# Keeping the node rows of a four-layer GNN in two PSUM banks behind the edge loop

## What was changed

The old rows enter PSUM banks 2 and 3 as matmuls with the identity before the output product of layer 1, which accumulates onto them; its scale moves into the copies of the transposed messages. Statistics and centring read the banks. The bias of layer 2 and the term `h` (as `diag(rstd) @ hn`) are added by matmuls, and the down blocks of layer 2 and the output of layer 3 accumulate into the same banks. Columns stay in plane order, weights and biases are reordered on their way in, and the last copies put the columns back. The high halves of the first four weight blocks of layer 2 are made by ScalarE behind its last edge chunk, the low halves of the first two by GpSimd. The up blocks use banks 1, 4, 5, 6 in place of 1, 2, 4, 5.

```diff
@@ sync: output
-            for g in range(2):
-                half = slice(g * 256, g * 256 + 256)
-                sp.wait_ge(out_ready[g], 1)
-                sp.dma_start(out_d[:, half], un[:, half]).then_inc(out_sent, 16)
+            sp.wait_ge(out_ready[0], 1)
+            sp.dma_start(out_d[:, 0:128], un[:, 0:128]).then_inc(out_sent, 16)
+            sp.wait_ge(out_ready[0], 2)
+            sp.wait_ge(out_ready[1], 1)
+            sp.dma_start(out_d[:, 128:512], un[:, 128:512]).then_inc(out_sent, 16)
@@ gpsimd, behind the edge loop
+            for j in range(2):
+                pool.wait_ge(l2w2_rounded, j + 1)
+                pool.tensor_tensor(l2w2_lo[:, j, :], l2w2[:, j, :], l2w2_hi[j][:, :],
+                                   ALU.subtract).then_inc(l2w2_pool, 1)
             root(5)
-            pool.wait_ge(rst_ready, 2)
-            pool.tensor_tensor(xs[:, :], xs[:, :], brow[:, 2, :], ALU.add).then_inc(hb2_ready, 1)
-            pool.wait_ge(rstd_ready, 5)
-            pool.tensor_scalar(un[:, :], hn[:, :], rstd[:, :], None, ALU.mult).then_inc(hb2_ready, 1)
-            pool.wait_ge(hb2_ready, 2)
-            pool.tensor_tensor(xs[:, :], xs[:, :], un[:, :], ALU.add).then_inc(hb2_ready, 1)
@@ scalar, behind the edge loop
+            act.wait_ge(in_l2w2, 16)
+            for n in range(4):
+                act.activation(l2w2_hi[n][:, :], l2w2[:, n, :], ACT.Copy).then_inc(l2w2_rounded, 1)
             act.wait_ge(bd_done, 1)
...
+            act.wait_ge(adjT_mm, 1)
+            act.activation(cnt_ds[:, :], P[7][:, 0:128], ACT.Copy).then_inc(adjT_ready, 1)
+            act.wait_ge(rstd_ready, 5)
+            act.activation(diag[:, :], ident[:, :], ACT.Copy, scale=rstd[:, :]).then_inc(diag_ready, 1)
@@ scalar, output
-            act.activation(un[:, 256:512], P[6][:, 0:256], ACT.Copy).then_inc(out_ready[1], 1)
+            act.activation(un[:, 128:512].rearrange("p (u m) -> p m u", m=3)[:, 1:3, :],
+                           P[3][:, 0:256].rearrange("p (m u) -> p m u", m=2), ACT.Copy).then_inc(out_ready[1], 1)
@@ vector
-            for n in range(5):
-                if n < 4:
-                    dve.wait_ge(l1_mm, n + 1)
-                    dve.scalar_tensor_tensor(out=plane[n], in0=P[2 + n][:, 0:128], scalar=final, in1=plane[n],
-                                             op0=ALU.mult, op1=ALU.add).then_inc(l1_done, 1)
-                if n >= 1:
-                    dve.wait_ge(l1_done, n)
-                    dve.bn_stats(stats[:, n - 1, :], plane[n - 1]).then_inc(dve_chain, 1)
...
-            relu_center(4)
+            def center_planes(made, before):
+                for g in range(2):
+                    dve.wait_ge(made, before + g + 1)
+                    dve.bn_stats(stats[:, g, :], P[2 + g][:, 0:256]).then_inc(dve_chain, 1)
...
+                stat(2)
+                for g in range(2):
+                    dve.tensor_scalar(hn[:, g * 256:g * 256 + 256], P[2 + g][:, 0:256], mv[:, 0:1], 0.0,
+                                      ALU.subtract, ALU.max).then_inc(h_ready, 1)
+            center_planes(l1_mm, 0)
...
-            for j in range(2):
-                link(dve.tensor_copy(l2w2_hi[j][:, :], l2w2[:, j, :]))
+            for j in (2, 3):
+                dve.wait_ge(l2w2_rounded, j + 1)
                 split_l2w2(j)
...
-            residual(3, 6, down2_mm, 2)
-            relu_center(2)
+            center_planes(down2_mm, 0)
...
-            dve.tensor_copy(un[:, 0:256], P[5][:, 0:256]).then_inc(out_ready[0], 1)
+            dve.tensor_copy(un[:, 0:128], P[2][:, 0:128]).then_inc(out_ready[0], 1)
+            dve.tensor_copy(un[:, 128:512:3], P[2][:, 128:256]).then_inc(out_ready[0], 1)
@@ tensor, behind the edge loop
+            x_planes = [xs[:, 0:128]] + [xs[:, 128 + m:512:3] for m in range(3)]
+            for n in range(4):
+                pe.matmul(plane(n), ident[:, :], x_planes[n], start=n % 2 == 0, stop=False, skip_group_check=True)
...
-            keep_clock(10)
+            keep_clock(6)
+            pe.transpose(P[7][:, 0:128], adj[:, :], ident[:, :]).then_inc(adjT_mm, 1)
             pe.wait_ge(h_ready, 6)
+            for g in range(2):
+                pe.matmul(P[2 + g][:, 0:256], ident[:, :], brow[:, 2, g * 256:g * 256 + 256], start=False, stop=False,
+                          skip_group_check=True)
+            pe.wait_ge(h_ready, 7)
             for j in range(DB):
                 last = pe.matmul(P[j // 2][:, j % 2 * 128:(j % 2 + 1) * 128], hn[:, j * 128:(j + 1) * 128],
                                  cnt_n[:, :], start=True, stop=True)
...
-            pe.transpose(P[7][:, 0:128], adj[:, :], ident[:, :]).then_inc(adjT_mm, 1)
+            pe.wait_ge(diag_ready, 1)
+            for g in range(2):
+                pe.matmul(P[2 + g][:, 0:256], diag[:, :], hn[:, g * 256:g * 256 + 256], start=False, stop=False,
+                          skip_group_check=True)
...
-            keep_clock(4)
-            pe.wait_ge(res_ready, 4)
+            keep_clock(8)
             for g in range(2):
-                pe.matmul(P[5 + g][:, 0:256], ident[:, :], xs[:, g * 256:g * 256 + 256], start=True, stop=False,
-                          skip_group_check=True)
-            keep_clock(2)
-            pe.wait_ge(h_ready, 7)
-            transposes(blocks(hn), 4, two_banks, hT_ready)
+                pe.wait_ge(h_ready, 8 + g)
+                transposes(blocks(hn)[2 * g:2 * g + 2], 2, two_banks[2 * g:2 * g + 2], hT_ready)
```

More of the change, by code:

```diff
@@ L38 @@
 LAG = 3
+L1_SCALE = (2 * MUL) ** -0.5 / AVG_NEIGH
 FEAT_ROWS = 32 * (SB - 1) + 2 * RB
@@ L167, in gnn_stack @@
         cnt_n = sb("cnt_n", [128, 128], f32)
+        diag = at("diag", o_tpw + 14 * chunk_bytes, [128, 128], f32)
         eps1 = sb("eps1", [128, 1], f32)
@@ L235, in gnn_stack @@
             sem("msg_dve"), sem("msgT_mm"), sem("msgT_dve"), sem("msgT_act"))
-        bd_done, l1_mm, l1_done = sem("bd_done"), sem("l1_mm"), sem("l1_done")
-        rst_mm, rst_ready, hb2_ready = sem("rst_mm"), sem("rst_ready"), sem("hb2_ready")
+        bd_done, l1_mm = sem("bd_done"), sem("l1_mm")
+        rst_mm, rst_ready, diag_ready, l2w2_pool = sem("rst_mm"), sem("rst_ready"), sem("diag_ready"), sem("l2w2_pool")
         up2_mm, up2_act, up2_lo, l2w2_rounded, l2w2_split, down2_step, down2_mm = (
@@ L530, in _ @@
             rounded(EC - 1, UNROLL - 1)
+            act.wait_ge(in_l2w2, 16)
+            for n in range(4):
+                act.activation(l2w2_hi[n][:, :], l2w2[:, n, :], ACT.Copy).then_inc(l2w2_rounded, 1)
             act.wait_ge(bd_done, 1)
-            act.activation(msgT[:, 4:7, :], P[7][:, 0:384], ACT.Copy).then_inc(msgT_act, 1)
-            act.activation(msgT[:, 7, :], P[7][:, 384:512], ACT.Copy, scale=3.0 ** -0.5).then_inc(msgT_act, 1)
+            act.activation(msgT[:, 4:7, :], P[7][:, 0:384], ACT.Copy, scale=L1_SCALE).then_inc(msgT_act, 1)
+            act.activation(msgT[:, 7, :], P[7][:, 384:512], ACT.Copy, scale=3.0 ** -0.5 * L1_SCALE).then_inc(msgT_act, 1)
+            act.wait_ge(adjT_mm, 1)
+            act.activation(cnt_ds[:, :], P[7][:, 0:128], ACT.Copy).then_inc(adjT_ready, 1)
+            act.wait_ge(rstd_ready, 5)
+            act.activation(diag[:, :], ident[:, :], ACT.Copy, scale=rstd[:, :]).then_inc(diag_ready, 1)
             act.wait_ge(rst_mm, 2)
             act.activation(hT[:, 2:4, :], P[1][:, 0:256], ACT.Copy).then_inc(rst_ready, 1)
-            act.wait_ge(adjT_mm, 1)
-            act.activation(cnt_ds[:, :], P[7][:, 0:128], ACT.Copy).then_inc(adjT_ready, 1)
-            act.wait_ge(in_l2w2, 16)
             for j in range(F2B):
@@ L545, in _ @@
                 for h in (hid2, hid2_hi):
-                    last = act.activation(h[j % 4][:, :], P[(1, 2, 4, 5)[j % 4]][:, 0:128], ACT.Relu,
+                    last = act.activation(h[j % 4][:, :], P[(1, 4, 5, 6)[j % 4]][:, 0:128], ACT.Relu,
                                           bias=cols[:, C_L2B1 + j:C_L2B1 + j + 1])
@@ L549, in _ @@
                 n = j + 2
[L550 to L553, removed]
+                if 4 <= n < F2B:
+                    act.wait_ge(down2_step, n - 3)
+                    if n < 6:
+                        act.wait_ge(l2w2_pool, n - 3)
+                    else:
+                        act.wait_ge(l2w2_split, n - 5)
                     act.activation(l2w2_hi[n % 4][:, :], l2w2[:, n, :], ACT.Copy).then_inc(l2w2_rounded, 1)
-            act.wait_ge(hT_ready, 4)
+            act.wait_ge(hT_ready, 5)
             act.activation(hT[:, 2:4, :], P[1][:, 0:256], ACT.Copy).then_inc(hT_act, 1)
             act.wait_ge(out_mm, 2)
-            act.activation(un[:, 256:512], P[6][:, 0:256], ACT.Copy).then_inc(out_ready[1], 1)
+            act.activation(un[:, 128:512].rearrange("p (u m) -> p m u", m=3)[:, 1:3, :],
+                           P[3][:, 0:256].rearrange("p (m u) -> p m u", m=2), ACT.Copy).then_inc(out_ready[1], 1)
         @block.vector
@@ L781, in _ @@
             dve.wait_ge(msgT_mm, 1)
```

(93 more changed lines are left out.)

## The program it belongs to

```python
h = relu(layernorm(x));  x = x + L0(h)            # attention and an MLP
h = relu(layernorm(x));  x = x + L1(h)            # messages over 4,096 edges
#   in L1: msg = segment_sum(m0, m1);  out = (msg0 @ W_out0, msg1 @ W_out1) / sqrt(256) / 10
h = relu(layernorm(x));  x = x + L2(h)
#   L2: rst = (1 + eps) * h + segment_sum(h[src], dst)
#       relu(rst @ W1 + b1) @ W2 + b2 + h         # 512 -> 1024 -> 512
h = relu(layernorm(x));  x = x + L3(h)
#   L3: z = relu(h @ W1 + b1) @ W2 + b2;  z + segment_sum(z[dst], src)   # 512 -> 64 -> 512
```

## Baseline

| | before |
|---|---|
| median of 3 runs | 172.91 us (172.85 to 172.93) |
| the profiled execution's own time | 172.84 us |
| its span in the profile | 171.1 us |
| granted TensorE clock | 1.0 of full speed |
| busy: TensorE, VectorE, ScalarE, GpSimd | 161.2, 131.5, 121.1, 96.6 us |

### Its profile

How to read it: one execution, slowest core, us unless ns; L and a number is a source line. 1 busy time by engine, 2 the same in 40 slices (tenths; PEclk the granted TensorE clock), 3 DMA queues, 4 the chain that set the end, 5 groups by cost and what they waited for, 6 DMA issues and landing times.

```text
span 171.1 us, 2944 instructions
## 1 busy us (share of the span) xinstructions
PE 161.2 (94%) x939; PEld 123.6 (72%) x939; DVE 131.5 (77%) x386; ACT 121.1 (71%) x316; POOL 96.6 (56%) x104
## 2 busy tenths in 40 slices
PE   7899999799999999999699999999999988889993
PEld 2236995566799999977477777777777765789851
DVE  1699999864289878587999999989899727796441
ACT  3377981974898887647899999999999910377100
POOL 2197076051899999138486877676776741560010
PEclk9999999999999999999999999999999999999999
DMA  5799999799614000000000002894000000000001
GB/s 148 179 404 430 423 420 412 276 420 414 272 57 188 4 0 0 4 2 0 2 0 0 0 0 54 326 437 171 0 0 6 0 0 0 4 0 0 0 0 61
DMA packets 4108, 21.85 MB, mean 128 GB/s; under 512 B 717, under 2 KB 1485, under 8 KB 2174
## 3 DMA queue, kind: packets, MB, share of 16 engines
q1 hardware_dynamic: 3822, 21.26, 31.6%
q10 hardware_dynamic: 272, 0.42, 0.7%
HBM read 21.42 MB, written 0.26 MB: 127 GB/s over the span
## 4 chain that ended last, share of the span: by engine, by line
PE 74%; DVE 13%; ACT 5%; DMA 3%; POOL 2%; issue 1%; DVEq 0%; POOLq 0%
PE bank L1031 12%; PE bank L989 8%; PE bank L1041 4%; PE bank L1038 4%; PE bank L1033 4%; PE bank L1022 4%; PE bank L1023 4%; PE bank L971 4%; PE bank L876 4%; PE bank L877 3%; PE bank L972 3%; PE bank L973 3%; PE bank L858 3%; PE bank L1090 3%; DMA xs<-in_x 3%; PE bank L955 2%
## 5 line engine op out<-in xcount | busy, mean ns | idle before, releaser
L384 POOL TENSOR_TENSOR ac_lo<-prod,ac_hi 128x512 fp32r<-128x512 f32 x32 | 41.0, 1282 | 16.1 <-ACT ac_hi L511 16.1
L505 ACT ACTIVATE ysel<-oh,cols 128x128 f32<-128x128 f32 x96 | 31.3, 393 | 0.0
L1031 PE MATMUL bank<-ysel,prod 128*128 128x384 f32 x64 | 25.9, 486 | 0.9 <-DVE prod L763 0.9
L367 POOL TENSOR_SCALAR gsel<-src_i,iota_p 128x128 fp32r<-128x128 int32 x32 | 24.5, 786 | 0.0
L325 POOL TENSOR_TENSOR rstd<-ve,neghalf 128x1 f32<-128x1 f32 x6 | 4.0, 664 | 35.3 <-DVE ve L575 35.3
L414 ACT ACTIVATE tpw<-bank 128x512 f32<-128x512 f32 x29 | 15.7, 598 | 7.5 <-PE bank L877 7.4
L511 ACT ACTIVATE ac_hi<-prod 128x512 fp32r<-128x512 f32 x32 | 19.9, 621 | 0.8 <-DVE prod L760 0.7
L1033 PEld LDWEIGHTS bank<-oh,prod 128*128 128x128 f32 x64 | 12.1, 190 | 8.5
L760 DVE TENSOR_TENSOR prod<-bank,tpw 128x384 f32<-128x384 f32 x32 | 17.5, 546 | 0.0
L989 PE MATMUL bank<-hT,w 128*128 128x128 f32 x128 | 16.7, 276 | 0.0
L989 PEld LDWEIGHTS bank<-hT,w 128*128 128x128 f32 x128 | 15.9, 191 | 0.9 <-ACT hT L433 0.4
(11 more groups left out here) (172 smaller groups left out, 396.7 us busy)
## 6 DMA issues: line engine op xcount, KB each, us to landing
w<-in_w SPq DMA_DIRECT2D x8, 1024.0 KB, 17.3
l2w<-in_l2w SPq DMA_DIRECT2D x2, 2048.0 KB, 10.3
wqk<-in_wqk SPq DMA_DIRECT2D x1, 2048.0 KB, 8.2
src_i<-in_srow SPq DMA_DIRECT2D x2, 1024.0 KB, 9.4
wv<-in_wv SPq DMA_DIRECT2D x1, 1024.0 KB, 10.4
wout<-in_wout SPq DMA_DIRECT2D x1, 1024.0 KB, 13.8
brow<-in_brow SPq DMA_DIRECT2D x1, 768.0 KB, 12.0
feat_wm<-in_feat ACTq DMA_DIRECT2D x1, 280.0 KB, 4.6
```

Of the source, the lines that this page charges most:

```text
L367: pool.tensor_scalar(gsel[g][:, i, :], src_i[g][:, i * 128:(i + 1) * 128], iota_p[:, :], None, ALU.is_equal).then_inc(gsel_ready, 1)
L384: pool.tensor_tensor(ac_lo[b][:, :], prod[b][:, 1:5, :].rearrange("p q u -> p (q u)"), ac_hi[b][:, :], ALU.subtract).then_inc(ac_left, 1)
L505: last = act.activation(ysel[k][:, m, :], one, ACT.Copy, scale=y_of(c, m + 1))
L1031: pe.matmul(P[7][:, 0:384], p[:, 0, :], ysel[k][:, :, :].rearrange("p m n -> p (m n)"), start=first, stop=last, skip_group_check=True)
```

## Expected

The prediction took one dependency chain through TensorE, VectorE and GpSimd as the bound, with no transfer awaited until the output. Its terms, 1.4 + 0.4 - 0.2 = 1.6 us saved, gave 171.3 us, range 170.7 to 172.2.

## On the chip

About level: a run takes 0.36% less time than it did.

The changed kernel takes 172.22 us (median of 20 runs, 171.47 to 173.12), the kernel before 172.85 us (20 runs). The ratio is 0.9964, with a 95% interval of 0.9951 to 0.9976: faster by 0.63 us, where 1.6 us were forecast, and 0.02 us outside the range. The profiled execution took 172.31 us, of which the span is 169.8 us. So the span fell by 1.3 us (from 171.1), the time by half of that. What the time has more than the span is called the time beyond the span here. Three of the 20 runs of the kernel before were in a slower state (175.57 to 175.98 us; without them the median is 172.81), and ratios, spans and times beyond the span go by the other runs.

What follows compares the result with a forecast made beforehand.

Steps and rivals of the forecast that it cites:

- the sum: Whole kernel: 1.4 us from the second MLP plus 0.4 behind it minus 0.2 of costs, 1.6 us saved.
- the cost ahead of the second MLP: Row matmuls ahead of the message transposes fill a wait, costing about 0.1 us; up blocks start where they did.
- The largest term: Start of second MLP: weight rounding and splitting moved off VectorE lets TensorE start down matmuls earlier; 1.4 us saved.
- The step: Second MLP: transposed rows there at about 146.9, then eight up and eight down blocks, ending near 159.8 without waits.
- the diagonal pair: Two matmuls with the diagonal behind the neighbour matmuls, ahead of the up blocks: 0.86 us, ending near 146.9.
- The identity product with the rows: Row matmuls ahead of the message transposes: fill a wait and cost about 0.1 us.
- the 0.9 us hoped for: VectorE ahead of the MLP: four additions and four statistics become two double-width statistics, about 0.9 us less.
- The bias pair: Two bias matmuls ahead of the neighbour matmuls: start near 144.45 when the second half is centred, take 0.86 us.
- The tail: Behind the MLP loop: row additions and identity pair drop out, transposes begin about 1.75 us after it, 0.4 us less.
- the 0.1 foreseen: At the output: the strided output and its wider last transfer give back 0.1 us.

## Afterwards

### Why the prediction was wrong

The forecast was 171.3 us; the kernel takes 172.22. The direction was right, the size was not: the gain is 0.63 us and not 1.6. Two terms of the sum failed in size. The time behind the last instruction of the profile (the time beyond the span), which the sum put at nothing, grew by 0.4 to 0.5 us, and the cost ahead of the second MLP, put at 0.1 us, is 0.44 us. The largest term, 1.4 us in the MLP, came out at 1.22 us, but from another cause than the one given. In a later set of runs on another chip the same changed kernel, run four times, gained 0.97 us (171.54 against 172.51).

The stages of five profiles show where it lies (us; each column from the two ends of a stage in the chain that ended last, but the first up matmul of the kernel before is read in TensorE's timeline, as its chain runs through VectorE there; the last copy is ScalarE's):

| kernel | edge loop ends at | to the first up matmul | to the end of the last down matmul | to the end of the last copy | to the end of the span |
|---|---|---|---|---|---|
| before | 139.53 | 7.81 | 14.09 | 7.39 | 2.23 |
| changed | 139.39 | 8.25 | 12.87 | 6.98 | 2.32 |
| before, GpSimd's row operations later | 139.57 | 7.79 | 13.13 | 7.39 | 2.23 |
| before, weight halves moved | 139.56 | 7.80 | 13.12 | 7.40 | 2.24 |
| changed, weight halves back on VectorE | 139.55 | 8.26 | 12.86 | 6.99 | 2.33 |

**The main cause of the gain is a collision that the change removed, between GpSimd and VectorE.** In the kernel before, GpSimd added the bias and the old term to the rows from 147.36 us on, while VectorE rounded and split the first weight blocks of the second MLP. The second rounding took 1.50 us beside it and 0.42 us without; the subtraction behind it took 1.06 us and not 0.69, and a low half of the hidden layer 1.37 us and not 0.28. TensorE waited for the first two before its first down matmul, and for the third before the next down block. Timeline of the kernel before:

```profile
147.34 2.94 PE L1090 MATMUL bank<-hT,l2w 128*128 128x128 f32 x24 [0.36 <-ACT hT L535]
...
150.70 0.38 PE L971 MATMUL bank<-l2w_hi,hid_lo 128*128 128x256 f32 x1 [0.42 <-DVE hid_lo L818]
...
152.59 0.19 PEld L971 LDWEIGHTS bank<-l2w_hi,hid_lo 128*128 128x128 f32 x1 [0.21 <-DVE hid_lo L818]
```

Starting GpSimd's three operations 4.6 us later, and nothing else, takes 0.96 us off the MLP (14.09 to 13.13) and brought the kernel from 172.51 to 171.64 us (ratio 0.9950, 0.9927 to 0.9973): nearly as much as the whole change in the same set of runs. From the end of the edge loop to the end of the span, the profiles have 31.52 us before, 30.54 with that one wait moved, and 30.42 with the whole change.

The second rounding started 0.49 us after GpSimd's first operation and ended 0.28 us after that one did (147.36 + 1.71 = 149.07; 149.35). By the Trainium skill, page "SBUF — State Buffer", section "SBUF: two separate sides", the port pair that the two engines share is an exclusive lock for a whole instruction. The 1.50 us agrees with a wait for the lock, and so does the 1.37 us, which ended 0.15 us after GpSimd's third operation (152.39; 152.54). The rows of GpSimd's second operation don't fit: the subtraction of 1.06 us and the low half behind it ended at 150.45 and 150.65 us, before that operation did (150.79). So the collision is shown by the moved wait; that the lock is its mechanism is not shown.

**The MLP term was near in size, wrong in cause.** The prediction put 1.4 us on VectorE's work itself and on its move to ScalarE and GpSimd; the stage gave 1.22 us. But with the weight work back on VectorE and the rows in PSUM, the stage is as short (12.86 us); with the weight work moved and the rows in SBUF it is 13.12 us. There VectorE still collides (its next two subtractions take 2.38 us beside GpSimd and 1.28 in the changed kernel), but the first down matmul no longer waits for it. Either half of the change removes the wait, and the two don't add up. The step also took 146.9 us, the end of VectorE's copy of the first half of the transposed rows, for the start of the up blocks. They wait for ScalarE's copy of the other half too and started at 147.34 us. The remaining 0.26 us (13.13 to 12.87) goes with the diagonal pair, which keeps TensorE at work while the copies are made: its 24 up pieces take 2.68 us behind it and 2.94 us behind an idle gap.

**Ahead of the MLP the prediction had 0.1 us of cost and missed 0.34.** The stage grew by 0.44 us (7.81 to 8.25). The identity product with the rows was taken to fill a wait at a cost of 0.1 us; it took 1.25 us, and the message transposes ended 0.41 us later from the end of the edge loop (1.28 to 1.69 us). The two wide statistics took 1.03 us less than the additions and statistics before them (1.92 to 0.89), but began 0.63 us later: those 0.41 us, and 0.22 us because the first one now waits for two planes of the product instead of one. With an aggregation of 0.22 us in place of 0.28, the variance was ready 0.47 us earlier, not the 0.9 us hoped for. The bias pair starts behind the centring, after an idle gap, and takes 1.13 us, not 0.86, and the neighbour product behind it 0.89 us, not 0.73: the row read before the change was only that part of it that lay on the chain.

**The tail came as forecast.** From the last down matmul to the last copy it took 6.98 us in place of 7.39, 0.41 us less, with the wider last transfer costing 0.09 us; the 0.1 foreseen was for that transfer and for the strided last copy (0.51 us in place of 0.38), which lies in the 6.98.

**What the sum lacked is time beyond the span.** Up to there the stages give -0.14 + 0.44 - 1.22 - 0.41 + 0.09, together -1.24 us of span against -1.6; the -0.14 lies ahead of the change and varies (in a second profile of the changed kernel the edge loop ended at 138.90 us). The rest was lost behind the last instruction: the kernel before spends 1.74 us there in its profiled run, and 1.74 to 1.86 us in 36 other runs; the changed kernel 1.78 to 2.85 us in 20 runs, 2.22 in the median. That is 0.4 to 0.5 us. In the two profiles of the changed kernel, and in that with the halves moved (1.91 to 3.67 us), a 16 KB instruction transfer stands behind the span; with 72 more instructions at TensorE's start it falls at 159.1 us, and the time beyond the span is 1.77 to 1.83 us and the kernel's time 171.50 us. The cause isn't settled: 28 more instruction rows in TensorE's program of the kernel before brought no such transfer into its trace, yet four of ten runs there had 1.96 to 2.35 us, and the changed kernel with the halves on VectorE had 2.13 to 2.20 us in every run, with no transfer behind the span.

### What to carry to other kernels

Before pricing an operation as an engine's own work, look for what runs beside it: the same cast with durations of 0.42 and 1.50 us in one trace is a sign of a collision, and moving the other engine's idle-time work by one semaphore tests it and may give what a rewrite gives. Two changes that remove the same wait don't add up, so price each one with the other already made. Take a stage's start from the last of all its producers, and when comparing small gains set the time beside the span: what lies behind the last instruction differed by half a microsecond between variants of this program.

### What was not expected

- The identity product paid for the step of what it streams. The first two of its eight pieces read contiguous columns and start 0.11 us apart; the six with a step of three floats start 0.17 us apart. The group has 1.25 us against 0.89 us for eight contiguous pieces of the same shape in the output product behind it. The Trainium skill, page "SBUF — State Buffer", section "Specifications (TRN2)", asks for two hits in each 16-byte line for full bandwidth; a step of 12 bytes has fewer in two lines of three, and the trace agrees.
- Two GpSimd subtractions of 128x512 took 2.52 us behind the edge loop of the changed kernel while VectorE copied from PSUM; those copies took 0.76 us for two, as before. Not every pair of operations on these two engines collides.
- The time beyond the span differs by kernel and not only by run: 1.78 to 1.82 us in ten runs of the kernel before with GpSimd's row operations later, 2.13 to 2.20 in eight of the changed kernel with the weight halves back on VectorE, 1.91 to 3.67 in nine of the kernel before with the halves moved.
